# The last expert's rows in a scratch array of their own, and a second join at the end

## The diff under test

All experts but the last scatter into `chosen` as before. The last expert's five tiles go into a new scratch array `late` with one row per token, also cleared at the start by four transfers of 256 KB; the row number is the identifier shifted right by one. `picked` is loaded when the first seven experts' scatters have landed, and joined with x1; `late` is loaded when the last five have landed, and is then added to x1 in a second pass of four additions, each followed by its store.

```diff
--- before.py
+++ after.py
@@ -35,6 +35,8 @@
     proj_tiles = c_proj.rearrange("e (f p) c -> p (e f) c", p=P)
     chosen = nc.dram_tensor("chosen", (N * TOP_K, C), mybir.dt.float32, kind="Internal").ap()
     chosen_rows = chosen.rearrange("(p n k) c -> p n k c", p=P, k=TOP_K)
+    late = nc.dram_tensor("late", (N, C), mybir.dt.float32, kind="Internal").ap()
+    late_rows = late.rearrange("(p n) c -> p n c", p=P)
 
     with ExitStack() as ctx:
         def sb(name, shape, dt=f32):
@@ -133,6 +135,8 @@
         h = sb("h", [P, 2, FT, CAP])
         y = sb("y", [P, 2, ST, C])
         picked = sb("picked", [P, SEQS * TT, TOP_K, C])
+        late_picked = sb("late_picked", [P, SEQS * TT, C])
+        late_token = sb("late_token", [P, ST], i32)
 
         bank = [ctx.enter_context(nc.psum_tensor(f"bank{i}", [P, 512], f32)) for i in range(4)]
         wide = ctx.enter_context(nc.psum_tensor("wide", [P, 4, 512], f32))
@@ -159,13 +163,14 @@
             "x2T_ps x2T_ready lg_ps top hot_ready hots_ready base_ready gap_ready egap pos_ps pos_read route p_chain "
             "seen_ready rows_ready slot_ready first_sent0 first_sent1 second_sent0 second_sent1 "
             "xe0 xe1 w1_0 w1_1 w2_0 w2_1 xeT_ps xhi_ready xlo_ready w1hi_ready w1lo_ready h_ps relu_done hsq_done ye_ps y_out spread0 spread1 tagged cleared "
-            "mix_in0 mix_in1 mix_in2 mix_in3 pair_sum mixed stored"
+            "mix_in0 mix_in1 mix_in2 mix_in3 late_in0 late_in1 late_in2 late_in3 pair_sum mixed_early late_named late_out mixed stored"
         ).split():
             S[name] = sem(name)
         ZEROED = 16
         first_sent, second_sent = [S["first_sent0"], S["first_sent1"]], [S["second_sent0"], S["second_sent1"]]
         spread_out = [S["spread0"], S["spread1"]]
-        mix_in = [S[f"mix_in{i}"] for i in range(MIX)]
+        mix_in, late_in = [S[f"mix_in{i}"] for i in range(MIX)], [S[f"late_in{i}"] for i in range(MIX)]
+        LAST = EXPERTS - 1
         xe_in, w1_in, w2_in = [S["xe0"], S["xe1"]], [S["w1_0"], S["w1_1"]], [S["w2_0"], S["w2_1"]]
 
 
@@ -234,6 +239,8 @@
 
             for n in range(2, SEQS * TT, 2):
                 sp.dma_start(chosen_rows[:, n:n + 2, :, :], zero_rows[:, 0:4, :]).then_inc(S["cleared"], 16)
+            for n in range(0, SEQS * TT, 4):
+                sp.dma_start(late_rows[:, n:n + 4, :], zero_rows[:, 0:4, :]).then_inc(S["cleared"], 16)
 
             for b in range(2):
                 sp.wait_ge(first_sent[b], away(SEQS + b, b))
@@ -259,11 +266,14 @@
             load(EXPERTS - 2, 0, 1)
 
 
-            for b in range(2):
-                sp.wait_ge(spread_out[b], EXPERTS // 2 * ST * 16)
+            sp.wait_ge(spread_out[1], LAST // 2 * ST * 16)
+            sp.wait_ge(spread_out[0], EXPERTS // 2 * ST * 16)
             W = SEQS * TT // MIX
             for i in range(MIX):
                 sp.dma_start(picked[:, i * W:(i + 1) * W, :, :], chosen_rows[:, i * W:(i + 1) * W, :, :]).then_inc(mix_in[i], 16)
+            sp.wait_ge(S["late_out"], ST * 16)
+            for i in range(MIX):
+                sp.dma_start(late_picked[:, i * W:(i + 1) * W, :], late_rows[:, i * W:(i + 1) * W, :]).then_inc(late_in[i], 16)
             for i in range(MIX):
                 sp.wait_ge(S["mixed"], i + 1)
                 sp.dma_start(out_tiles[:, i * W:(i + 1) * W, :], x1[:, i * W:(i + 1) * W, :]).then_inc(S["stored"], 16)
@@ -359,7 +369,7 @@
                     dispatch(s - 2, b, 1, 0)
             steps(pool, step, SEQS)
 
-            pool.wait_ge(S["cleared"], (SEQS * TT // 2 - 1) * 16)
+            pool.wait_ge(S["cleared"], (SEQS * TT // 2 - 1 + SEQS * TT // 4) * 16)
 
             def scatter(e, b, j):
 
@@ -369,9 +379,20 @@
                     in_=y[:, b, j, :], in_offset=None, bounds_check=N * TOP_K - 1,
                     oob_is_err=False).then_inc(spread_out[b], 16)
 
-            for e in range(EXPERTS):
+            def scatter_last(b, j):
+
+                pool.wait_ge(S["y_out"], LAST * ST + j + 1)
+                nc.gpsimd.indirect_dma_start(
+                    out=late, out_offset=bass.IndirectOffsetOnAxis(ap=late_token[:, j:j + 1].bitcast(u32), axis=0),
+                    in_=y[:, b, j, :], in_offset=None, bounds_check=N - 1,
+                    oob_is_err=False).then_inc(S["late_out"], 16)
+
+            for e in range(LAST):
                 for j in range(ST):
                     scatter(e, e % 2, j)
+            pool.wait_ge(S["late_named"], 1)
+            for j in range(ST):
+                scatter_last(LAST % 2, j)
 
 
         @block.scalar
@@ -918,6 +939,11 @@
                     dve.wait_ge(spread_out[b], left(e, b))
                 nc.vector.tensor_copy(tags[:, b, :, :].bitcast(i32), xe[:, b, :, C:ROW].bitcast(i32)).then_inc(S["tagged"], 1)
 
+            def name_last(b):
+                dve.wait_ge(S["tagged"], LAST + 1)
+                nc.vector.tensor_scalar(late_token[:, :], tags[:, b, :, 1].bitcast(i32), 1, None,
+                                        ALU.logical_shift_right).then_inc(S["late_named"], 1)
+
             def scale_y(e, b, j):
 
                 dve.wait_ge(S["ye_ps"], e * ST + j + 1)
@@ -928,6 +954,8 @@
                 nc.vector.tensor_scalar(y[:, b, j, :], YP[(b + j) % 2], tags[:, b, j, 0:1], None, ALU.mult).then_inc(S["y_out"], 1)
 
             def step(s, b, o):
+                if isinstance(s, int) and s == LAST:
+                    name_last(b)
                 if within(s, EXPERTS):
                     square(s, b, 2)
                     square(s, b, 3)
@@ -959,7 +987,12 @@
                 nc.vector.tensor_tensor(picked[:, part, 0, :], picked[:, part, 0, :], picked[:, part, 1, :],
                                         ALU.add).then_inc(S["pair_sum"], 1)
                 dve.wait_ge(S["pair_sum"], i + 1)
-                nc.vector.tensor_tensor(x1[:, part, :], x1[:, part, :], picked[:, part, 0, :], ALU.add).then_inc(S["mixed"], 1)
+                nc.vector.tensor_tensor(x1[:, part, :], x1[:, part, :], picked[:, part, 0, :], ALU.add).then_inc(S["mixed_early"], 1)
+            for i in range(MIX):
+                part = slice(i * W, (i + 1) * W)
+                dve.wait_ge(late_in[i], 16)
+                dve.wait_ge(S["mixed_early"], i + 1)
+                nc.vector.tensor_tensor(x1[:, part, :], x1[:, part, :], late_picked[:, part, :], ALU.add).then_inc(S["mixed"], 1)
 
 
         @block.tensor
```

## The program it belongs to

```python
top_logits, top_idx = jax.lax.top_k(logits, TOP_K)          # TOP_K = 2, E = 8
router_probs = jax.nn.softmax(top_logits, axis=-1)
...                                                         # rank of a token in its expert; valid = rank < capacity
buf = jnp.zeros((E, capacity, C)).at[top_idx, rank_c].add(contrib)
h = jnp.square(jax.nn.relu(jnp.einsum('ecd,edf->ecf', buf, c_fc)))
expert_out = jnp.einsum('ecf,efd->ecd', h, c_proj)
gathered = expert_out[top_idx, rank_c]
out = jnp.sum(gathered * probs_masked[..., None], axis=1)   # and x = x1 + out
```

## Baseline

| | |
|---|---|
| Median time of three runs | 241.33 us (241.0 to 241.67) |
| Time of the profiled execution | 239.22 us |
| Span of its profile | 237.3 us |
| Mean granted clock of TensorE | 0.927 of full speed |
| PE busy | 185.9 us, 78% |
| DVE busy | 174.6 us, 74% |
| ACT busy | 116.1 us, 49% |
| POOL busy | 125.7 us, 53% |
| DMA issues `chosen<-y,tags` | 40, landing in a median 2.2 us |

### Its profile

One profiled execution on the slowest core, in us unless ns is written; L12 is line 12 of the kernel. 1 busy time (PEld: TensorE's weight loads), 2 busy tenths in 40 slices (PEclk: granted clock), 3 DMA queues, 4 the chain that ended last, 5 costly groups with the idle time before them and its releaser, 6 DMA issues.

```text
span 237.3 us, 4223 instructions
## 1 busy us (share of the span) xinstructions
PE 185.9 (78%) x1167; PEld 158.8 (67%) x1167; DVE 174.6 (74%) x547; ACT 116.1 (49%) x289; POOL 125.7 (53%) x138
## 2 busy tenths in 40 slices
PE   6779999978798787895952796989998999997000
PEld 5358877756676656674831684989998999997000
DVE  4699899989999999999956403775865865754034
ACT  4668789576575865646053303824624525411000
POOL 8106563558596684957756450063655645666500
PEclk9979999999999999998697589999999999999855
DMA  4999900000000000001001114351633623201086
GB/s 102 295 262 203 327 30 0 0 27 23 1 34 11 22 22 0 34 15 34 11 11 45 38 45 112 100 146 45 188 89 100 191 64 132 80 29 38 29 311 219
DMA packets 24976, 20.58 MB, mean 87 GB/s; under 512 B 2336, under 2 KB 21424, under 8 KB 24960
## 3 DMA queue, kind: packets, MB, share of 16 engines
q1 hardware_dynamic: 22560, 15.89, 24.6%
q0 software_dynamic: 2400, 4.50, 5.6%
HBM read 10.34 MB, written 10.56 MB: 88 GB/s over the span
## 4 chain that ended last, share of the span: by engine, by line
PE 30%; DVE 28%; issue 19%; DMA 11%; ACT 5%; SPq 2%; POOL 1%; DVEq 1%; POOLq 1%; ACTq 0%
PE bank L1174 12%; PE wide L1162 10%; DVE state L708 6%; DMA xe<-slots 6%; DVE wide L697 3%; DVE gap L764 3%; PE bank L1149 2%; DMA xall<-L_attn_x 2%; DMA picked<-chosen 2%; PE bank L1006 2%; PE wide L1057 1%; DVE top_i L760 1%; DVE x L962 1%; DVE x L727 1%; PE bank L1007 1%
## 5 line engine op out<-in xcount | busy, mean ns | idle before, releaser
L367 POOL DMA_INDIRECT chosen<-y,tags x40 | 40.9, 1023 | 42.3 <-DVE y L928 35.5
L312 POOL TENSOR_TENSOR qs<-state,qT 128x512 f32<-128x512 f32 x32 | 40.9, 1277 | 31.8 <-DVE state L708 31.6
L339 POOL DMA_INDIRECT slots<-rows,slot x32 | 31.7, 990 | 16.5 <-issue 13.3
L708 DVE TENSOR_TENSOR_SCAN state<-decay,wide 128x512 f32<-128x512 f32 x32 | 38.7, 1209 | 0.4 <-ACT decay L433 0.2
L1174 PE MATMUL bank<-w,h 128*128 128x128 f32 x320 | 37.1, 276 | 1.7 <-issue 1.7
L1174 PEld LDWEIGHTS bank<-w,h 128*128 128x128 f32 x320 | 36.6, 192 | 1.9 <-issue 1.9
L1044 PE MATMUL wide<-qs,pick 128*128 128x256 f32 x128 | 34.4, 403 | 2.5 <-POOL qs L312 2.3
L911 DVE TENSOR_TENSOR h<-h_relu 128x640 f32<-128x640 f32 x32 | 26.4, 826 | 4.0 <-ACT h_relu L591 3.5
L1044 PEld LDWEIGHTS wide<-qs,pick 128*128 128x128 f32 x128 | 23.0, 196 | 9.2 <-POOL qs L312 5.8
L591 ACT ACTIVATE h_relu<-wide 128x640 f32<-128x640 f32 x32 | 22.1, 706 | 10.6 <-PE wide L1162 8.3
L928 DVE TENSOR_SCALAR y<-bank,tags 128x128 f32<-128x128 f32 x40 | 13.4, 348 | 18.7 <-PE bank L1174 18.7
(11 more groups left out here) (143 smaller groups left out, 385.1 us busy)
## 6 DMA issues: line engine op xcount, KB each, us to landing
slots<-empty_rows SPq DMA_DIRECT2D x8, 325.0 KB, 8.9
xe<-slots SPq DMA_DIRECT2D x8, 325.0 KB, 3.2
w<-L_ffn_c_fc SPq DMA_DIRECT2D x8, 256.0 KB, 3.9
w<-L_ffn_c_proj SPq DMA_DIRECT2D x8, 256.0 KB, 3.7
picked<-chosen SPq DMA_DIRECT2D x4, 512.0 KB, 5.3
chosen<-zero_rows SPq DMA_DIRECT2D x7, 256.0 KB, 6.5
out<-x SPq DMA_DIRECT2D x4, 256.0 KB, 2.4
chosen<-y,tags POOLq DMA_INDIRECT x40, 2.2
```

The lines of the kernel that those rows point to most:

```text
L312: nc.gpsimd.tensor_tensor(qs[:, j % 2, :].rearrange("p (e t) -> p e t", e=2), state[:, j % 2, :].rearrange("p (e t) -> p e t", e=2), qT[:, ...
L339: nc.gpsimd.indirect_dma_start(out=slots, out_offset=bass.IndirectOffsetOnAxis(ap=slot[:, b, t, c:c + 1].bitcast(u32), axis=0), in_=rows[: ...
L367: nc.gpsimd.indirect_dma_start(out=chosen, out_offset=bass.IndirectOffsetOnAxis(ap=tags[:, b, j, 1:2].bitcast(u32), axis=0), in_=y[:, b, j ...
L708: nc.vector.tensor_tensor_scan(state[:, j % 2, :], decay[:, b, :], VE[j % 2], 0.0, ALU.mult, ALU.add).then_inc(S["scan_done"], 1)
```

## Measured

The kernel now needs 0.55% less time.

The changed kernel takes 239.12 us (median of 20 runs, 237.78 to 240.92) against 240.72 us before (20 runs, 239.18 to 242.15). The ratio is 0.9945, with a 95% interval of 0.9919 to 0.997: about 1.3 us less (0.7 to 2.0 us by the interval).

What follows compares the result with a forecast made beforehand. A serial tail was taken as the bound: scatter landed at 225.6 us, late loads at 230.3 us, then addition and store to 233.9 us against 237.3 us. Gain 3.4 us, 0.3 us held back: 238.2 us, range 236.9 to 239.9 us.

Steps and rivals of the forecast that it cites:

- last addition: After the last late load lands: one VectorE addition of 0.69 us on the new chain.
- 0.7 us more because the big loads now share the DMA engines: Last scatter's landing: 0.7 us allowed above 2.2 us, for shared DMA engines and VectorE active beside GpSimd; landed at 225.6 us.
- I estimate 4.7 us for the last of the four: Four 256 KB late loads behind the last scatter: the last lands after 4.7 us, at 230.3 us.
- The unchanged 2.9 us of store: Kernel end: the last store ends the span 2.9 us behind the last addition, as before the change.
- 0.3 us for stores and loads that collide: Late loads and stores at the end: 0.3 us held back from the 3.4 us gain for collisions.
- The big loads left: Behind the scatters of the expert before the last: big loads leave near 217.6 us, the first landing near 221.6 us.
- the first pass of eight additions: VectorE makes the eight additions from about 221.6 to 227.1 us, while the last scatters are under way.
- The added clears and the shift: Four clears near the start, the shift in a wait of VectorE for ScalarE: both claimed free.
- The way to the other side: Last scatters queue behind 2 MB of loads, the extra round trip eats the gain: 241.8 us; chance of slower 0.06.

## Afterwards

### Why the prediction was right in direction and off in size

**What the change does.** It takes the 2 MB of loads of the array that the first seven experts fill (the big loads) and eight additions off the end by running them beside the last expert's scatters, and pays with a second load (the late loads, four of 256 KB), addition and store behind those scatters. Both were forecast, and both are there. With the overlap taken out, by holding the big loads, too, until the last scatter had landed, the kernel took 243.53 us, ratio 1.0126 to the kernel before; with it 239.12 us, ratio 0.9945. In the profiles, from the issue of the last scatter to the end, the kernel before takes 14.65 us, the change without overlap 18.04 us, the change 13.39 us. The second pass without overlap costs 3.39 us (additions in a row 2.6 us, a longer end of the stores 0.8 us), the overlap gives back 4.65 us, and 1.26 us are kept, which fits the 1.3 us by the ratio.

**The time.** Forecast were 238.2 us and a range of 236.9 to 239.9 us, from a kernel before of 241.33 us: a gain of 3.1 us. Measured were 239.12 us and a gain of 1.3 us by the ratio, 1.6 us by the medians. The direction held; the gain was about half of what was forecast. That the time lies in the range is in part luck: 20 runs put the kernel before at 240.72 us, 0.6 us below the three runs that the forecast started from, and 241.33 us times the measured ratio is 240.0 us, just above the range. The gain fell short because three transfers of the new chain were sized too short, by 0.87 us for the late loads, 0.71 us for the last scatter and 0.53 us for the stores:

| From the last scatter's issue | forecast us | measured us |
|---|---|---|
| last scatter lands | 2.95 | 3.66 |
| first late load issued to last landed | 4.7 | 5.57 |
| last addition | 0.69 | 0.69 |
| last addition's end to the end of the span | 2.9 | 3.43 |
| sum (with 0.05 us of gaps in the measured one, to rounding) | 11.24 | 13.40 |

**"0.7 us more because the big loads now share the DMA engines".** The forecast gave the last scatter 2.2 us and this allowance. The big loads were the right cause and the allowance half of what it took: 3.66 - 2.23 = 1.43 us. It is shown to be the big loads: when they were replaced by loads of the input at an earlier time (the output is then not the block's), the last scatter landed in 2.28 us and the time from its issue to the end fell from 13.39 to 12.34 us; with the big loads held back until the scatters had landed, the last scatter landed in 2.24 us. VectorE's activity, named beside it in the forecast, played no part that shows. In the changed kernel the last big load landed at about 226.4 us (issued at 219.5 us, 6.9 us to landing) and the last scatter at 226.8 us; the gap was about 0.4 us, too, in the kernel with its stores held back and in the one with the late loads on two queues, which both kept the big loads beside the scatters. This suggests, and does not show, that the end of the big loads sets the landing of the last scatter. The five late scatters landed in a median 5.3 us, so a row of the same operation with no big loads beside it (2.2 us) was the wrong row to read. The Trainium skill, page "DMA: Bandwidth & Descriptors", section "Latency and other measured facts", says that the latency of HBM, a main part of a transfer's fixed cost, grows under high load. The traces agree in direction (5.3 us in place of 2.2 us, with the DMA engines busy for 0.79 of the stretch from the first big load's issue to the last scatter's landing); they do not tell the share of HBM from that of the DMA engines.

**"I estimate 4.7 us for the last of the four" late loads.** From the first issue to the last landing it was 5.57 us. Two explanations were tried, and neither accounts for it: with the stores held back the last load still landed after 5.45 us, and with the loads issued from two queues each landed later, 4.4 to 5.5 us after its issue in place of 3.1 to 4.0 us. In the kernel with loads of the input at an earlier time in place of the big ones it was even 6.23 us. What sets these times was not found.

**"The unchanged 2.9 us of store".** From the end of the last addition to the end of the span it was 3.43 us. Before, two additions stood between stores, which left over 230.43 to 234.79 us; now one addition does, and they leave over 230.65 to 233.46 us. When all four were held until the last addition, they took 5.52 us from there to the end. The median landing of a store went from 2.4 to 2.9 us. So the end was not unchanged: its stores are closer together. The forecast held back 0.3 us for stores and loads that collide. That pair hardly showed, as the loads took 5.57 us with stores in flight and 5.45 us without; whether the loads slowed the first stores was not tested, but the last store left after the last late load had landed (232.35 us).

**What held.** The big loads left at 218.12 us (forecast 217.6 us), the first pass of eight additions ran from 222.34 us (forecast 221.6 us) to 227.85 us, and was hidden: it ended before the first late load landed, at 229.9 us. The added clears and the shift cost nothing that shows: the profile after lags by 0.32 us before the clears are even issued, and by the same 0.32 us at the end of the attention stage; VectorE's operations just ahead of the shift and just behind it both lag by 0.40 us.

**The way to the other side.** The forecast named one way to lose: the scatters queue behind the big loads, and the late loads land no sooner than the loads of the kernel before. It came true in part. The longer landing of the last scatter took 1.43 us of the 4.1 us by which the forecast chain, without its allowance of 0.7 us, was shorter. Counted from the issue of the last scatter, the first addition behind the scatters started after 6.82 us, where it had started after 6.33 us: the first late load did land later than the first load of the kernel before. But from that addition to the end it took 6.57 us in place of 8.32 us, because eight of the additions were already made. Of these 1.75 us, 0.49 us went to the later start, and 1.26 us are left.

### What to carry to other kernels

When a join is split so that most of it runs beside the last transfers, price the new chain with every transfer under the load that the split itself creates: here a 64 KB scatter (128 rows of 512 bytes) took 3.66 us in place of 2.2 us. What a second pass leaves at the end is not its arithmetic alone (0.69 us) but a full round trip, 9.7 us from the late loads' issue to the end, in place of 12.4 us for the one pass before. A run with the overlap taken out tells what the second pass adds without it (3.39 us here) and what the overlap gives back (4.65 us).

### What was not expected of the hardware

Scatters of 64 KB landed in a median 2.2 us with no big loads beside them and in 5.3 us beside 2 MB of loads, and the delay followed the loads when they were moved to an earlier time (4.8 us for the earlier scatters, 2.2 us for the late ones). Spreading four 256 KB loads over two queues made the first land 1.2 us later (4.36 against 3.1 us) and the kernel no faster (239.99 against 239.12 us). Four stores of 256 KB issued together took 5.52 us to the end of the kernel, with the DMA engines busy for 0.64 of the time.
